# A transformer block on one core: statistics, deviations, row normalisation and turns of the second routing reordered

## The diff under test

VectorE keeps the statistics of steps 0 to 2 ahead of the loop, and forms those of step n + 3 behind the whole chain of step n. GpSimd forms the scales one step at a time: 0, 1 and 2 ahead of the loop, then those of step n + 2 ahead of the scatter of step n, from n = 1. ScalarE normalises step 1 ahead of the first exponential, and behind the exponential of step n copies the turned rows of step n + 1 and then normalises step n + 2. TensorE turns step n + 1 ahead of the counts of step n.

```diff
@@ -1722,7 +1722,7 @@
         W = G * P
         NS = T // W
         NB = 5
-        SETS = ((0, 1), (1, 3), (3, 5), (5, NS))
+        FIRST = 3
         ident = m.sb("ident", [P, P])
         ones_h, tri_h = m.sb("ones_h", [P, P], BF16), m.sb("tri_h", [P, P], BF16)
         iota_m, iota_i = m.sb("iota_m", [P, NM]), m.sb("iota_i", [P, NM], I32)
@@ -1824,7 +1824,7 @@
             pool.wait_ge(made, 14)
 
             def scale_of(k):
-                a, z = SETS[k][0] * G, SETS[k][1] * G
+                a, z = k * G, (k + 1) * G
                 pool.wait_ge(s_var, z)
                 pool.tensor_scalar(varied[:, a:z], mv[:, a:z, 1], LN_EPS, None, ALU.add).then_inc(s_rstd, 1)
                 pool.wait_ge(s_rstd, 4 * k + 1)
@@ -1834,11 +1834,11 @@
                 pool.wait_ge(s_rstd, 4 * k + 3)
                 pool.tensor_scalar(nbias[:, a:z], shift[:, a:z], -1.0, None, ALU.mult).then_inc(s_rstd, 1)
 
-            scale_of(0)
-            scale_of(1)
+            for n in range(FIRST):
+                scale_of(n)
             for n in range(NS):
-                if n in (1, 3):
-                    scale_of(n // 2 + 2)
+                if n and n + FIRST - 1 < NS:
+                    scale_of(n + FIRST - 1)
                 pool.wait_ge(s_hn, (n + 1) * G)
                 pool.wait_ge(s_e2, n + 1)
                 pool.wait_ge(s_slot, n + 1)
@@ -1856,7 +1856,7 @@
 
             def front(n):
                 t0 = first_tile(n)
-                act.wait_ge(s_rstd, 4 * (1 + sum(n >= z for _, z in SETS)))
+                act.wait_ge(s_rstd, 4 * (n + 1))
                 for t in range(G):
                     at = n * G + t
                     nc.scalar.activation(hx[:, t0 + t, 0:D], acc[:, t0 + t, :], ACT.Identity,
@@ -1873,13 +1873,14 @@
 
             front(0)
             keep(0)
+            front(1)
             for n in range(NS):
                 act.wait_ge(s_dist, n + 1)
                 nc.scalar.activation(ex[:, :, :], dist[:, :, :], ACT.Exp).then_inc(s_ex, 1)
-                for later in (1, 2) if n == 0 else (n + 2,):
-                    if later < NS:
-                        front(later)
-                        keep(later)
+                if n + 1 < NS:
+                    keep(n + 1)
+                if n + 2 < NS:
+                    front(n + 2)
             for e in range(MS):
                 act.wait_ge(w12_mm, e + 1)
                 nc.scalar.copy(w12[:, e, :, :].rearrange("p k n -> p (k n)"), p_T[e % 2][:, 0:KC * P]).then_inc(w12_in, 1)
@@ -1909,8 +1910,7 @@
                     nc.vector.bn_aggr(mv[:, n * G + t, :], stats[:, n * G + t, :]).then_inc(s_var, 1)
 
             CH = 12
-            AHEAD = ((3,), (4,), (5, 6), (7,))
-            for n in range(SETS[1][1]):
+            for n in range(FIRST):
                 stats_of(n)
             for n in range(NS):
                 t0, t1 = first_tile(n), first_tile(n) + G
@@ -1921,8 +1921,6 @@
                 dve.wait_ge(s_chain, n * CH + 1)
                 nc.vector.tensor_tensor(dist[:, :, :], logit, mx[:, :].unsqueeze(2).to_broadcast([P, G, NM]),
                                         ALU.subtract).then_inc(s_dist, 1)
-                for later in AHEAD[n] if n < len(AHEAD) else ():
-                    stats_of(later)
                 dve.wait_ge(s_ex, n + 1)
                 nc.vector.tensor_reduce(esum[:, :], ex[:, :, :], AX.X, ALU.add).then_inc(s_chain, 1)
                 dve.wait_ge(s_chain, n * CH + 2)
@@ -1977,6 +1975,8 @@
                 nc.vector.tensor_copy(slot[:, t0:t1, :], slot_f[:, :, :]).then_inc(s_slot, 1)
                 nc.vector.scalar_tensor_tensor(tw[:, t0:t1, :], slot_f[:, :, :], FAR / 2, wts[:, :, :], ALU.is_lt, ALU.mult
                                                ).then_inc(s_tw, 1)
+                if n + FIRST < NS:
+                    stats_of(n + FIRST)
 
         @block.tensor
         def _(pe):
@@ -2031,13 +2031,11 @@
             pe.wait_ge(gate_in, 16)
             logits(0)
             for n in range(NS):
+                if n + 1 < NS:
+                    turn(n + 1)
                 counts(n)
-                if n == 0:
-                    turn(1)
                 if n + 1 < NS:
                     logits(n + 1)
-                if n + 2 < NS:
-                    turn(n + 2)
                 if n == NS - 2:
                     low_rank()
```

## The program it belongs to

```python
x = x + ffn(_layernorm(x))                  # both expert outputs are added to the stream
h = _layernorm(x)                           # (x - mean) / sqrt(var + 1e-5), 256 wide
probs = softmax(h @ w_gate, -1)             # 4 memories
rw, sel = top_k(probs, 2)
rw = rw / rw.sum(-1, keepdims=True)
# each row's place in its memory is a count of rows with the same choice;
# each memory keeps its last CAP rows, the others are masked
...
```

## Where the time went without the edit

| | |
|---|---|
| median of 3 runs | 2499.81 us (2498.53 to 2507.68) |
| profiled execution, its own time | 2522.7 us |
| its span in the profile | 2521.0 us |
| TensorE, VectorE busy | 2123.9 us (84%), 1816.8 us (72%) |
| ScalarE, GpSimd busy | 1546.2 us (61%), 1521.3 us (60%) |
| phase_route, first to last instruction | 1411.50 to 1547.95 us |
| next phase's first instruction on GpSimd | 1554.46 us |

### One profiled run, no edit

One profiled execution on the slowest core, in us unless ns is written; L12 is line 12 of the kernel. 1 busy time (PEld: TensorE's weight loads), 2 busy tenths in 40 slices (PEclk: granted clock), 3 DMA queues, 4 the chain that ended last, 5 costly groups with the idle time before them and its releaser, 6 DMA issues. The chain is left out here.

```text
span 2521.0 us, 107266 instructions
## 1 busy us (share of the span) xinstructions
PE 2123.9 (84%) x43952; PEld 1629.8 (65%) x43952; DVE 1816.8 (72%) x4507; ACT 1546.2 (61%) x3824; POOL 1521.3 (60%) x3168
## 2 busy tenths in 40 slices
PE   8789999999999999988499443899999997876893
PEld 5557777777767777765378342677767765654782
DVE  6689999989989998846355552677777775764456
ACT  5578889988888988824233221566766664653330
POOL 3367778877878887885545365454445444356452
PEclk9989999999999999998799655899999998888896
DMA  6911111111121111134466443111111110733456
GB/s 214 281 53 43 47 48 47 43 50 43 46 76 50 43 43 50 24 127 164 114 216 208 165 159 118 31 52 50 54 49 51 43 35 30 250 147 115 143 149 227
DMA packets 188837, 245.65 MB, mean 97 GB/s; under 512 B 41673, under 2 KB 144982, under 8 KB 187457
## 3 DMA queue, kind: packets, MB, share of 16 engines
q1 hardware_dynamic: 161824, 182.08, 24.1%
q0 software_dynamic: 19872, 50.41, 5.9%
q10 hardware_dynamic: 6656, 6.31, 0.9%
HBM read 136.08 MB, written 106.50 MB: 96 GB/s over the span
## 5 line engine op out<-in xcount | busy, mean ns | idle before, releaser
L672 ACT ACTIVATE at_E<-at_S,at_mn 128x1024 f32<-128x1024 f32 (+7 forms) x704 | 592.1, 847 | 58.9 <-DVE at_mn L741 45.6
L741 DVE TENSOR_REDUCE at_mn<-at_S 128x1 f32<-128x1024 f32 (+3 forms) x448 | 484.5, 1100 | 6.2 <-PE at_S L851 5.8
L892 PE MATMUL at_pcs<-at_E,at_c 128*32 128x256 f32 (+1 forms) x4864 | 410.6, 339 | 2.5 <-issue 2.4
L851 PE MATMUL at_S<-am_sk,am_sq 96*32 96x512 bf16 (+3 forms) x4608 | 375.3, 348 | 9.3 <-ACT at_E L672 2.3
L609 POOL TENSOR_TENSOR at_kvo<-am_kh,am_vh 128x256 f32<-128x256 f32 x512 | 304.8, 629 | 0.1
L892 PEld LDWEIGHTS at_pcs<-at_E,at_c 128*32 128x32 f32 x4864 | 227.1, 109 | 27.1 <-issue 5.4
L1363 POOL DMA_INDIRECT expert_out<-m_ysb,m_dst x158 | 155.4, 984 | 133.7 <-issue 75.2
L594 POOL TENSOR_TENSOR at_half<-at_half 128x128 f32<-128x128 f32 (+4 forms) x640 | 185.5, 290 | 50.1
L662 ACT ACTIVATE at_Tt<-at_S,at_mn 128x192 f32<-128x192 f32 x512 | 174.1, 431 | 59.9 <-DVE at_mn L729 59.8
L851 PEld LDWEIGHTS at_S<-am_sk,am_sq 96*32 96x32 bf16 x4608 | 146.6, 97 | 81.1 <-ACT at_E L672 31.7
L892 PE MATMUL at_pcs<-at_Tt,at_c 128*32 128x128 f32 x1024 | 177.9, 275 | 0.9 <-issue 0.9
(11 more groups left out here) (393 smaller groups left out, 5711.6 us busy)
## 6 DMA issues: line engine op xcount, KB each, us to landing
m_xg<-expert_rows SPq DMA_DIRECT2D x158, 129.0 KB
am_sq<-q_parts SPq DMA_DIRECT2D x192, 64.0 KB, 2.4
am_sk<-k_parts SPq DMA_DIRECT2D x192, 64.0 KB, 2.3
memory_rows<-m_blank SPq DMA_DIRECT2D x16, 516.0 KB
gl_hx<-memory_rows SPq DMA_DIRECT2D x32, 258.0 KB, 4.5
m_wgu<-in_f_wgu SPq DMA_DIRECT2D x2, 4096.0 KB
rt_yin<-expert_out SPq DMA_DIRECT2D x7, 1024.0 KB, 12.3
fn_yin<-expert_out SPq DMA_DIRECT2D x7, 1024.0 KB, 8.1
```

What stands on the lines that cost most here:

```text
L672: ins = nc.scalar.activation(E[:, at:at + w], S[v % NS_B][:, i * CW:i * CW + w], ACT.Exp, bias=mn[:, q, s, 1 + j:2 + j], scale=-1.0, accum ...
L741: nc.vector.tensor_reduce(mn[:, q, :, :].rearrange("p s k -> p (s k)")[:, at[0]:at[0] + 1], S[v % NS_B][:, 0:w], AX.X, ALU.min).then_inc(s ...
L851: ins = nc.tensor.matmul(S[v % NS_B][x, at:at + cw], sq[:, u, t * P + x.start:t * P + x.stop], sk[:, u, c0 + c:c0 + c + cw], start=True, s ...
L892: ins = nc.tensor.matmul(pcs[j * R:(j + 1) * R, cols[0]:cols[1]].rearrange("p (b c) -> p b c", c=P), lhsT, rhs, start=(n, j) not in touche ...
```

## Expected

The prediction took the routing phase to be bound by GpSimd's train of scatters at 12.8 us a step, which could only come forward. The phase ends 5 to 6 us earlier: 2499.8 - 5.8 = 2494 us, range 2487 to 2501.

## On the chip

Run time stayed within half a per cent, down by 0.37%.

| | before | changed |
|---|---|---|
| median | 2499.22 us (2498.45 to 2507.68, 8 runs) | 2490.48 us (2485.72 to 2495.56, 8 runs) |
| ratio, 95% interval | | 0.9963, 0.9951 to 0.9975 |
| profiled execution, its span | 2522.7, 2521.0 us | 2492.23, 2490.5 us |
| routing phase in the profile | 142.96 us | 136.75 us |

The change is worth 8.7 us between the medians, and by the interval between 6.2 and 12.2 us. The spans of the two profiled executions differ by 30.5 us, which is not the change: the same kernels' medians lie 8.7 us apart, and the execution profiled before was longer than any of its timed runs. So the measure used from here on is the length of the routing phase itself, from GpSimd's first instruction in it (`rt_ident`) to its first in the next phase (`ready_ident`). It became 6.2 us shorter.

The account below looks back on a forecast made before the run.

Parts of the forecast that it names:

- The first scatter comes about 4.8 us earlier: Step 0 on VectorE: with step 3's statistics behind the chain, the first scatter leaves near 1438 instead of 1442.68.
- The weights of the next phase hold up the second group: Second group, released at 1461.02 with DMA engines 95% busy: weights triggered some 5 us earlier let it start near 1456.
- the scatters already run at their own pace: GpSimd's scatters, steps 1 to 7: 12.8 us a step, last group waiting 2.81 us for earlier scatters, not a slot.
- If the weights don't hold up the first group at all: Landing of the first group of scatters: without any delay from the weights, up to 10 us are gained.
- The scales of one step: GpSimd, ahead of each of five groups: 2.4 us a set, hidden in a 2.8 us wait for landing scatters.
- VectorE's chain fits into a step: VectorE, each step: a chain of some 4.8 us plus 5 us of statistics fits into 12.8 us.
- The strongest way to the other side: GpSimd's scales not hidden: 5 x 2.4 = 12 us against 6 gained, about 2506 us; no chance of its own given.

## Looking back

### Why the time fell by 8.7 us, and what the prediction had right and wrong

The main cause: in the kernel before, VectorE did 5 us of statistics for step 3 between step 0's softmax difference and sum, and with that delayed step 0's slots, TensorE's work behind them and every later group of scatters. Moving these statistics behind the chain, and nothing else, shortened the routing phase from 142.96 to 139.12 us; putting them back into the changed kernel lengthened it from 136.75 to 140.50 (4.1 above another profiled execution of the changed kernel, 136.38). So about 3.8 of the phase's 6.2 us come from this one move, by both tests.

The rest, about 2.4 us, comes from the other parts of the change. With the first move alone step 2's scatters still waited 3.52 us for slots, as VectorE formed the statistics of steps 5 and 6 ahead of step 2's sum, and left 0.9 us later than in the changed kernel; those of step 3 left 2.4 us later, behind the scales of three steps. These two weren't moved one by one. The new order of ScalarE and TensorE adds little: the changed kernel without it took 136.99 us, 0.2 and 0.6 above the two with it.

The prediction, point by point:

- The first scatter comes about 4.8 us earlier: it came 4.7 earlier. Right.
- The weights of the next phase hold up the second group, and come forward with step 2's turned rows, so that this group gains about 5 us: their first load was issued 5.4 us earlier, and the group gained 5.5 us. That the weights hold this group was shown: loaded one step later in the kernel before, they let it leave at 45.1 instead of 49.5 us. How much of the gain the earlier load brought isn't shown: wherever the weights followed step 2's turned rows, the second group left 17.2 to 18.3 us behind the first, while their first load came anywhere from 33.9 to 39.7 us into the phase. The Trainium skill, in "DMA: Bandwidth & Descriptors", section "Issuing engines are not separate DMA queues", says that DMAs of all issuing engines run on the same 16 DMA engines and interleave. The trace agrees: scatters from GpSimd were held about 4 us by loads from the sync engine.
- From the second group on, the scatters already run at their own pace, 12.8 us a step; the change can bring this train forward but hardly shorten it. This is the step that failed as a mechanism, though its size held: from the first scatter of step 1 to that of step 7 it took 77.0 us before and 76.6 changed. Two of the six distances before were not the train's own pace. One of 12.9 us looked like it, but ended with a wait for slots. These came just when the scatters of the step before had landed, so nothing could come forward until VectorE's order let the slots come forward too. That is what the kernel before with later weights showed: the second group left 4.4 us earlier, the third waited 6.52 us for its slots, and the phase took 142.95 us, as before. The other, 13.9 us, held the 3.3 us of scales for three steps (1483.94 to 1487.22), at least 1.2 us above the 12.4 to 12.7 of the groups behind it. The prediction counted nothing for either. That the train kept its length is partly luck: the finer scales took away that long distance and made three of the others up to 0.6 us longer, and the slots of step 2, late by VectorE's order before, came 16 us earlier because the same change moved the statistics of all the later steps behind the chains. With only step 3's statistics moved the train took 78.4 us.
- If the weights don't hold up the first group at all, up to 10 us are gained. With the weights loaded one step later the changed kernel had its second group 9.5 us ahead of the kernel before, but the third then waited for the landing beside the weights, and the phase was 7.3 us shorter than before.
- The scales of one step, 2.4 us on GpSimd ahead of each group, stay hidden behind the landing of the group before. Nearly right: they took 2.0 to 2.3 us, the scatters behind them started 0.62 us after them, and from step 2 to step 7 a group took 12.7 us, (120.6 - 57.0) / 5, against 12.4 at best before. The last two groups, which have no scales ahead of them, waited 2.57 and 2.78 us for the landing; scales and those 0.62 us together fill 2.65 us of a group without other waits, which is all of that room. The Trainium skill, in the same page's section "Anatomy of one DMA — SWDGE (gpsimd) path", puts the fixed cost of a DMA from GpSimd at about 2.0 us, most of it the confirmation that the last byte landed. The 2.57 and 2.78 us lie somewhat above that figure. Beside the weights, in the wait ahead of the second group, the same stretch took 7.1 us in the changed kernel and 8.0 in the one before.
- VectorE's chain fits into a step: right. Step 3's slots were written at 1470.43, and its scatters left at 1477.61.
- The strongest way to the other side was scales that aren't hidden, 2506 us; it didn't come about.

The time, 2490.5 us, is 3.5 below the predicted 2494 and inside the range of 2487 to 2501. Of the 8.7 us between the medians the routing phase accounts for 6.2. In a second comparison of the two kernels the medians lay 7.8 us apart, and the phase was 6.6 us shorter than in the one profile of the kernel before. The remaining 1.2 to 2.5 us are not explained. They lie within the intervals, whose lower ends are 6.2 and 4.7 us. In the only profile of the kernel before, the next phase took 587.3 us and in the changed one 568.6, but nearly all of those 18.7 us belong to that one execution: the kernel before with later weights took 572.6 us in it, that with step 3's statistics moved 571.7, and the changed kernel with them put back 572.4. The changed kernel took 570.6 in its other profile, 570.9 with later weights and 571.4 with the old order of ScalarE and TensorE. Whether a microsecond or two there belongs to the change stays open. For the same reason the 142.96 us before rest on an execution that was slow elsewhere. In two other kernels with step 3's statistics in their old place the first scatter left at 30.7 and 30.9 us instead of 31.2, so the kernel before may be a few tenths of a microsecond shorter than that in the routing phase, and the gain smaller by as much.

### What to carry to other kernels

Look at the instructions that stand between two links of a serial chain on an in-order engine, the first step's above all: work for later steps, put there to fill a wait of 0.3 us, took 5 us, and the delay was handed to all eight groups. Before a train of equal steps is called limited by its own pace, look at each distance and its releaser, not at the mean: a distance of the usual length can still end with another wait that comes just as late, and a releaser that recurs in the last steps says nothing of the ones in the middle. And a wait that is really there (the weights ahead of the second group) need not set the end: taking it away saved 0.0 us in one kernel and 0.7 to 1.1 in the other, because another order or the next group's landing took it over.

### What the runs showed of the hardware

GpSimd's power of two operands costs by the column: 1.12 us for 4 columns, 1.67 for 8 and 2.30 for 12 on 128 partitions, about 0.15 us a column over 0.5 us. The other three operations of a set take 0.20 to 0.52 us each, nearly the same whatever its width, so forming the scales step by step costs more in sum: eight sets took 17.2 us from first to last operation, the four sets before 11.3 us. The finer sets paid all the same, because a set of one step (2.0 to 2.3 us inside the loop) fits into the landing time of a group of scatters, which one set of three steps (3.3 us) didn't.

From the end of a group's last issue to the first scatter of the next, a group that waited for nothing but the landing took 2.35 to 2.81 us, with the DMA engines 13 to 16% busy in that wait. Ahead of the second group, beside the weights and with the DMA engines 87 and 97% busy, it took 7.1 us in the changed kernel and 8.0 in the one before.
